# Node network on one core: counts loaded early and turned inside the first propagation, norms pipelined and reordered

## The diff under test

Counts are loaded in three parts while layer 3 ends (the space is that of weights and T1), and remain unscaled. The scaling is split: ACT multiplies the rows by dinv as it normalises them (RSD, NMD, or one more pass in the middle norm), and DVE multiplies by -dinv of the target as it takes a propagation's groups from PSUM. The turning of a counts tile follows one group each in the first propagation, and DVE instead of ACT copies it out. The norm before the propagation and the middle norm run in three batches beside the matmuls before them. In the layers the last batch's order is changed: low_T of row 3 comes at step 4 and ahead of row 4, the turn of the last tile comes ahead of its statistics, and WD is split in the next stage. The third network's WV is loaded and split later. The diff, cut to its core:

```diff
...
-        DENSE = view(aT3, P, NT, N)
+        CN = [view(aW + i * N if i < 6 else aT1 + (i - 6) * N, P, N) for i in range(NT)]
+        COUNT_PARTS = [(0, 3, view(aW, P, 3, N)), (3, 6, view(aW + 3 * N, P, 3, N)), (6, NT, view(aT1, P, 4, N))]
+        XR = view(aP + 2 * KC * D, P, 6, D)
+        W1 = [view(aP + k * KC * D, 128, KC * D) for k in (0, 1, 2, 0)]
...
-        CTS = [view(aW + (2 + k) * KC * D, P, N) for k in range(2)]
+        CTS = [view(aW + 6 * N, P, N), view(aP + 3 * KC * D, P, N)]
...
-            more = more or dict(res_in0=32)
+            more = more or dict(res_in0=32, res_in1=32)
...
-        norm_stage("pre1", "relu")
-        stage("dense", dense_ready=NT)
-        stage("prop1", grp_done=12, out_a=6, out_d=6)
+        norm_stage("pre1", "relu", batches=len(BATCHES), vs_ready=NT)
+        stage("prop1", grp_done=12, out_d=12)
...
-        norm_stage("mid1", "affine", gb_in=32)
-        stage("prop2", grp_done=12, out_a=6, out_d=6)
-        stage("conv2", w0_in=16, w1_in=16, w2_in=16, w4_in=16, w3_in=16, hi_ready=3, w_ready=3, upd_done=NT, x_upd=NT)
+        norm_stage("mid1", "affine", batches=len(BATCHES), gb_in=32, vs_ready=NT)
+        stage("prop2", grp_done=12, out_d=12)
+        stage("conv2", w0_in=16, w1_in=16, w2_in=16, w3_in=16, hi_ready=2, w_ready=2, upd_done=NT, x_upd=NT)
...
+            def load_counts(k):
+                a, b, dst = COUNT_PARTS[k]
+                load_tile(sp, dst, cnt_rows[a:b].rearrange("t p d -> p t d"), f"cnt_in{k}")
...
                 load(WD.raw, A["w0"][L, 5], "w5_in")
+                if L == LAYERS - 1:
+                    load_tile(sp, XR, x_tiles[:, 0:6, :], "res_in0")
                 wait(sp, S["upd_done"], t("upd_done"), NT)
+                if L == LAYERS - 1:
+                    load_counts(0)
...
                 else:
-                    load_tile(sp, V, A["x"].rearrange("(t p) d -> p t d", p=P), "res_in0")
+                    load_tile(sp, V[:, 6:NT, :], x_tiles[:, 6:NT, :], "res_in1")
+                    sp.wait_ge(S["dinv_out"], 16)
+                    load(DINVB, dinv_dram[:, :].rearrange("(o t) p -> o (t p)", o=1).to_broadcast([128, N]), "dinv_in")
+                    for k in (1, 2):
+                        load_counts(k)
...
-                if L == LAYERS - 1:
-                    sp.wait_ge(S["dinv_out"], 16)
-                    load(DINVB, dinv_dram[:, :].rearrange("(o t) p -> o (t p)", o=1).to_broadcast([P, N]), "dinv_in")
...
-            for k in range(NT // 2):
-                load_tile(sp, DENSE[:, 2 * k:2 * k + 2, :], cnt_rows[2 * k:2 * k + 2].rearrange("t p d -> p t d"), f"dense_in{k}")
-            wait(sp, S["oT_out"], at("dense")("oT_out"))
-            load(W[:, 0, :], A["w1"][0], "w0_in")
-            load(W[:, 1, :], A["w1"][1], "w1_in")
+            load(W1[0], A["w1"][0], "w0_in")
+            load(W1[1], A["w1"][1], "w1_in")
+            wait(sp, S["x_upd"], at("pre1")("x_upd"))
+            load(W1[2], A["w1"][2], "w2_in")
...
-            for k in range(2):
-                sp.wait_ge(S[f"ct_saved{k}"], 32 * NT // 2)
-            load(W[:, 2, :], A["w1"][2], "w2_in")
-            load(W[:, 3, :], A["w1"][3], "w3_in")
+            wait(sp, S["upd_done"], at("mid1")("upd_done"))
+            load(W1[3], A["w1"][3], "w3_in")
...
-            load(WV.raw, A["w2"][2], "w4_in")
...
                 load(xs_rows[i], X[:, i, :], "x_saved")
+            load(WV.raw, A["w2"][2], "w2_in")
...
+            def scaled(t, k):
+                a, b = BATCHES[k]
+                wait(v, S["std_ready"], t("std_ready"), k + 1)
+                step(v.reciprocal(RSTD[:, a:b], STD[:, a:b]))
+                v.tensor_tensor(RSD[:, a:b], RSTD[:, a:b], DINV[:, a:b], ALU.mult)
+                step(v.scalar_tensor_tensor(NMR[:, a:b], MV[:, a:b, 0], -1.0, RSTD[:, a:b], ALU.mult, ALU.mult))
+                v.tensor_tensor(NMD[:, a:b], NMR[:, a:b], DINV[:, a:b], ALU.mult).then_inc(S["rstd_ready"], 1)
...
+                    if i >= 2 and slope is not None:
+                        wait(v, S["vs_ready"], t("vs_ready"), i - 1)
...
-                    if not alone and d == LEAD + 1:
+                    if in_parts and not alone and d == LEAD + 1:
                         scales(t, 2, *BATCHES[2])
-                    if in_parts and d >= 2:
+                    if in_parts and d >= 2 and (alone or d != LEAD):
                         low_T(t, d - 2)
+                    if in_parts and not alone and d == LEAD - 1:
+                        low_T(t, d - 1)
                     if d < NT:
                         row(d)
...
+            def last_update(t, norm_at):
+                for i in range(NT):
+                    if i == NT - 1:
+                        scaled(norm_at, 1)
+                    wait(v, S[f"res_in{i // 6}"], t(f"res_in{i // 6}"), 32)
+                    step(v.tensor_tensor(X[:, i, :], X[:, i, :], XR[:, i, :] if i < 6 else V[:, i, :], ALU.add))
+                    wait(v, S["upd_done"], t("upd_done"), i + 1)
+                    v.tensor_tensor(X[:, i, :], X[:, i, :], bank(i % 4), ALU.add).then_inc(S["x_upd"], 1)
+                    if i:
+                        wait(v, S["x_upd"], t("x_upd"), i)
+                        o = v.bn_stats(BN[:, i - 1, :], X[:, i - 1, :])
+                    if i in (4, 8):
+                        step(o)
+                        statistics(norm_at, i // 4 - 1, *BATCHES[i // 4 - 1])
+                    if i == 5:
+                        scaled(norm_at, 0)
+                wait(v, S["x_upd"], t("x_upd"), NT)
+                step(v.bn_stats(BN[:, NT - 1, :], X[:, NT - 1, :]))
+                statistics(norm_at, 2, *BATCHES[2])
+                scaled(norm_at, 2)
+            def first_conv(t, t_norm):
+                row = norm_turns(t_norm, "affine", slope=0.01, in_parts=False)
+                for i in range(NT):
+                    wait(v, S["upd_done"], t("upd_done"), i + 1)
+                    v.tensor_copy(V[:, i, :], bank(i % 4)).then_inc(S["x_upd"], 1)
+                    wait(v, S["x_upd"], t("x_upd"), i + 1)
+                    o = v.bn_stats(BN[:, i, :], V[:, i, :])
+                    if i in (3, 7):
+                        step(o)
+                        statistics(t_norm, i // 4, *BATCHES[i // 4])
+                        scales(t_norm, i // 4, *BATCHES[i // 4])
+                    for d in {3: [0, 1], 4: [2], 5: [3], 7: [4, 5]}.get(i, []):
+                        row(d)
+                step(o)
+                statistics(t_norm, 2, *BATCHES[2])
+                row(6)
+                row(7)
+                scales(t_norm, 2, *BATCHES[2])
+                row(8)
+                row(9)
+            def take_scaled(t, counts=False):
+                g = 0
+                for j, (a, n) in enumerate(CHUNKS):
+                    for m in range(KC):
+                        wait(v, S["grp_done"], t("grp_done"), g + 1)
+                        v.tensor_tensor(T2[:, m, a:a + n], bank((g + 2) % 3, 128, n), DINVB[:, a:a + n], ALU.mult).then_inc(S["out_d"], 1)
+                        if counts and g < NT:
+                            turned_counts(g)
+                        g += 1
+            def turned_counts(i):
+                v.wait_ge(S["ct_done"], i + 1)
+                if i >= 2:
+                    v.wait_ge(S[f"ct_saved{i % 2}"], 32 * (i // 2))
+                v.tensor_copy(CTS[i % 2][:, 0:500], bank(3, P, 500))
+                v.tensor_copy(CTS[i % 2][:, 500:1000], bank(6, P, 500))
+                v.tensor_copy(CTS[i % 2][:, 1000:N], bank(7, P, 250)).then_inc(S["ct_out"], 1)
...
+                    if turn is not None and i == NT - 1:
+                        turn(i - LEAD)
...
-                        if i in (5, 9):
-                            scales(norm_at, i // 4 - 1, *BATCHES[i // 4 - 1])
-                        if i >= 5:
-                            turn(i - 5)
+                        if i == LEAD:
+                            scales(norm_at, 0, *BATCHES[0])
+                        if LEAD <= i < NT - 1:
+                            turn(i - LEAD)
+                        if i == NT - 2:
+                            scales(norm_at, 1, *BATCHES[1])
                     if i in split_after:
                         low_part(split_after[i], t, list(split_after).index(i))
...
+                    if j == 1:
+                        low_part(WD, t_down, 1)
...
-                update(at(f"wo.{L}"), X, split_after={4: WU, 6: WD}, norm_at=t, turn=turn)
-                up(at(f"up.{L}"), turn, None if last else WK, MERGE_AT[f"up.{L}"])
+                update(at(f"wo.{L}"), X, split_after={6: WU}, norm_at=t, turn=turn)
+                up(at(f"up.{L}"), turn, at(f"wo.{L}"), None if last else WK, MERGE_AT[f"up.{L}"])
...
                 if last:
-                    update(at(f"down.{L}"), X, residual=True)
+                    v.wait_ge(S["dinv_in"], 16)
+                    step(v.tensor_scalar(DINVB, DINVB, -1.0, None, ALU.mult))
```

(165 more changed lines are left out.)

13 lines of the change are left out of this document (4 added, 9 removed).

## The computation

```python
h = relu(layernorm(x)); x = x + net0(h)   # 4 layers: norm, attention, norm, MLP
h = relu(layernorm(x)); x = x + net1(h)
h = relu(layernorm(x)); x = x + net2(h)
h = relu(layernorm(x)); x = x + net3(h)

def net1(h):                              # the second network
    dinv = where(deg > 0, rsqrt(max(deg, 1)), 0)
    norm = -dinv[src] * dinv[dst]
    prop = lambda y: segment_sum(y[src] * norm[:, None], dst)
    y = h @ W1_0 + prop(h) @ W1_1 + b1
    y = leaky_relu(layer_norm(y, gamma, beta), 0.01)
    return y @ W2_0 + prop(y) @ W2_1 + b2
```

## Baseline

| what | value |
|---|---|
| median of three runs | 3446.47 us |
| the profiled execution, its own time | 3433.51 us |
| span of its profile | 3431.7 us |
| mean granted TensorE clock, share of full | 0.958 |
| PE busy | 3013.6 us, 88% |
| PE weight loads | 2283.7 us, 67% |
| DVE busy | 1625.7 us, 47% |
| ACT busy | 1057.4 us, 31% |
| POOL busy | 780.4 us, 23% |
| chain that ended last: PE, DVE, POOL, issue, DMA | 72%, 10%, 7%, 5%, 3% |

### Profiler output for the unedited kernel

The page is one execution under the profiler, slowest core; times in us unless marked ns, Lnnn a source line. Parts: engine busy times, 40 slices in busy tenths (PEclk is TensorE's granted clock), DMA queues, the critical chain, the costliest instruction groups (busy, mean ns, idle before and its releaser), DMA issues.

```text
span 3431.7 us, 40183 instructions
## 1 busy us (share of the span) xinstructions
PE 3013.6 (88%) x16396; PEld 2283.7 (67%) x16396; DVE 1625.7 (47%) x3073; ACT 1057.4 (31%) x1478; POOL 780.4 (23%) x532
## 2 busy tenths in 40 slices
PE   3878359989999889998899998698979899999998
PEld 3776248867788677887678876453537677776644
DVE  7895036555355563545635455103042555555422
ACT  0013036542354332443415433201121333333300
POOL 4888820012244220442203431100000000000000
PEclk9999779999999999999999999799989899999999
DMA  7432289631111110111101113600112554342030
GB/s 221 73 57 25 19 205 324 219 109 34 26 32 25 38 46 26 32 25 38 46 18 32 32 27 72 167 0 0 45 33 53 124 118 110 89 95 78 15 105 30
DMA packets 127249, 245.73 MB, mean 72 GB/s; under 512 B 81768, under 2 KB 83993, under 8 KB 121340
## 3 DMA queue, kind: packets, MB, share of 16 engines
q1 hardware_dynamic: 29341, 152.36, 16.1%
q0 software_dynamic: 91648, 64.84, 9.8%
q10 hardware_dynamic: 6078, 25.97, 2.1%
HBM read 160.81 MB, written 87.59 MB: 72 GB/s over the span
## 4 chain that ended last, share of the span: by engine, by line
PE 72%; DVE 10%; POOL 7%; issue 5%; DMA 3%; ACT 2%; POOLq 0%; SPq 0%; DVEq 0%; ACTq 0%
PE banks L1451 15%; PE banks L1468 13%; PE banks L1458 7%; PE banks L1389 7%; PE banks L1530 6%; POOL cnt_odd L516 4%; PE banks L1398 4%; PE banks L1399 3%; PE banks L1400 3%; PE banks L1408 3%; POOL cnt_tab L516 3%; PE banks L1409 3%; PE banks L1410 3%; DVE arena L805 2%; DMA ct_tab<-arena 1%
## 5 line engine op out<-in xcount | busy, mean ns | idle before, releaser
L1451 PE MATMUL banks<-arena 128*125 128x500 f32 (+3 forms) x1440 | 552.2, 519 | 18.7 <-ACT arena L1244 4.4
L1468 PE MATMUL banks<-arena 125*125 125x128 f32 (+1 forms) x4800 | 558.9, 272 | 0.0
L1468 PEld LDWEIGHTS banks<-arena 125*125 125x125 f32 x4800 | 543.0, 188 | 0.0
L805 DVE CUSTOM_DVE_ANT_0 arena<-banks,arena 125x1250 f32<-125x1250 f32 x240 | 427.6, 1782 | 9.3 <-issue 9.3
L1451 PEld LDWEIGHTS banks<-arena 128*125 128x125 f32 (+1 forms) x1440 | 250.6, 187 | 256.4 <-issue 249.7
L541 POOL DMA_INDIRECT bia_tab<-arena x160 | 198.6, 1241 | 922.7 <-DVE arena L781 880.0
L1458 PE MATMUL banks<-arena 125*125 125x125 f32 x2400 | 312.2, 278 | 101.9 <-ACT arena L1248 101.6
L1244 ACT ACTIVATE arena<-banks 125x750 f32<-125x750 f32 x240 | 191.0, 796 | 651.0 <-PE banks L1458 648.2
L1458 PEld LDWEIGHTS banks<-arena 125*125 125x125 f32 x2400 | 292.5, 190 | 133.3 <-ACT arena L1248 104.8
L1248 ACT ACTIVATE arena<-arena 125x1250 f32<-125x1250 f32 x240 | 320.7, 1336 | 88.9 <-DVE arena L808 88.5
L804 DVE MEMSET arena<- 125x1 f32 x240 | 14.2, 59 | 564.1 <-PE banks L1451 494.9
(11 more groups left out here) (225 smaller groups left out, 4363.5 us busy)
## 6 DMA issues: line engine op xcount, KB each, us to landing
bia_tab<-arena POOLq DMA_DIRECT2D x9, 5000.0 KB, 68.7
arena<-bia_tab SPq DMA_DIRECT2D x9, 4375.0 KB
arena<-in_w SPq DMA_DIRECT2D x32, 1024.0 KB, 5.3
arena<-lc_tab SPq DMA_DIRECT2D x30, 546.9 KB
arena<-key_dram SPq DMA_DIRECT2D x19, 500.0 KB, 4.3
cnt_tab<-arena ACTq DMA_DIRECT2D x1, 6187.5 KB, 28.8
cnt_odd<-arena ACTq DMA_DIRECT2D x1, 6187.5 KB, 44.4
cnt_tab<-cnt_odd POOLq DMA_DIRECT2D x10, 610.4 KB, 8.9
```

Source lines behind the costliest of these rows:

```text
L805: v.tensor_tensor_reduce(out=pairs(PR[:, n % 2, :]), in0=halves(n % 2), in1=add, scale=1.0, scalar=-3.0e38, op0=ALU.add, op1=ALU.max, accu ...
L1451: o = pe.matmul(hv[:, a:a + w, :], q, k[:, a * 250:(a + w) * 250], start=True, stop=True)
L1468: o = pe.matmul(bank(6 + i % 2)[:, h * dh:(h + 1) * dh], PT[:, n % 2, j * P:(j + 1) * P], V[:, j, h * dh:(h + 1) * dh], start=(j == 0), st ...
```

## On the chip

Run time went down by 3.5%.

The changed kernel takes 3324.32 us (median of four runs, 3322.56 to 3335.19) against 3447.43 us before (3446.31 to 3451.7): ratio 0.9647, 95% interval 0.9625 to 0.967, so 123 us or 3.5% faster. The forecast was 3354 us, between 3334 and 3382. It had the direction, and the time lies 10 us under the range.

What follows compares the result with a forecast made beforehand. The prediction took TensorE and the handovers between stages as the bound where the change acts. It summed 50 + 11 + 28 = 89 us, plus some clock, to 3446 - 92 = 3354 us, between 3334 and 3382.

Steps and rivals of the forecast that it cites:

- The entry into the second network: Layer 3's end to first propagation: gap and propagation fall from 151 to about 102 us; with layer 3's last update, 50 saved.
- The middle norm: Before the propagation's last product: six rows done under the convolution cut the wait from 25 to about 13 us, 11 saved.
- The layers: Seven layer borders and the third network's end: 6.8 us becomes about 2.2, eight at 4.6 give 37, counted as 28.
- The quarter that was to return: Next chunk after each border: about a quarter of the 37 us comes back as waits, leaving 28.
- 3 us of clock for the whole kernel: Whole kernel: some lost clock comes back, taking the saving from 89 to 92 us.
- The strongest way to a slower kernel: First propagation: ten stores at 16.4 us take 164 against 102; early loads delay layer 3's weights by 40; about 3455 us.

## Looking back

### Why the prediction was right in direction and too small

**What made the kernel faster.** Two things carry the 111 us between the two traces. The second network gave 68.4 us: the 66 us between layer 3 and the first propagation became none, at the price of a propagation 13 us longer, and a shorter middle norm gave another 14. And the stage borders of the layers, with the stages beside them, gave 44.5 us. Undone on their own, the layers' order costs 46.7 us (3371.03 against 3324.32), loading the counts behind the layer 31.0 us (3355.36), and turning them ahead of the propagation 32.7 us (3357.01). The last two are not parts of a sum: each alone opens the gap again.

**The entry into the second network: right.** Forecast: the propagation becomes 102 us against 151 for gap and propagation before, with about 2 us more from layer 3's last update, together 50. Measured: it starts with the layer's last matmul and takes 99.3 us against 65.8 + 86.1 before, 52.6 saved, and the update took 30.3 instead of 31.8 us. The propagation is under its 102 us since a turned tile took 1.09 us; the forecast had read 1.28 from a row of the third network's attention. It was both a load and a chain of stores. With late loads PE waited until 2117.3 for the last part; with the tiles turned in advance, the stores with two buffers set the pace, 43.1 us for ten tiles. Interleaved with groups of 8.4 us, neither shows: PE was busy 99.88 us of the 100 from 2085 on. That the counts stay unscaled was not undone alone. In the gap before, from 2134 to 2200, PE had waited 29.3 us for ScalarE's copies of the tiles and 7.7 for the load, and for none of VectorE's scaling, so the trace gives that part no share of the gap.

**The middle norm: right in kind, a little small.** Forecast 25 us down to 13, 11 saved. The wait for the last product fell from 25.2 to 14.4 us, and from the first convolution to the second the kernel won 14.0 us. With the first six rows taken late the same stretch took 18.3 us more, which is more than the change had won. The likely reason is that each row now also makes a round through ScalarE for its scaling, as the chain shows; that wasn't run apart.

**The layers: the term that was mis-sized.** The forecast took 4.6 us at each of eight borders, 37 in all, and then let a quarter return as waits at the next chunk of columns, leaving 28. The 4.6 was nearly right: a border went from 6.8 to 2.5 us, and TensorE's waits for low parts fell from 60.7 us with the old order to 25.1, which is 4.4 us at each of eight. The quarter that was to return did not: the waits fell by as much as the borders did, and TensorE's pause at the next chunk of the MLP stayed at 2.8 us, as before. What the stages beside the borders gave was left out altogether. With the old order put back the kernel took 46.7 us more; by trace 46.5 of it arose at the seven borders of the layers and 4.2 at the third network's, less 4.3 by which layer 0's attention happened to end earlier; that attention, which nothing here touches, took from 308.5 to 314.2 us over the eight traces.

The 46.5 us at seven borders, against 24.5 forecast for them, are made up as follows: the borders themselves 7 x 4.25 = 30; the attention's projections behind three of them 6.6 (62.9 to 63.7 us became 61.2); the update ahead of the MLP 4 (35.1 to 34.1 us, four times); the MLP's projections 1.6; the first tile of two of these updates, which had run at half clock, 3.0; and 1.5 at one border where the kernel with the old order happened to wait for a load.

**The clock was a missing part.** Before, the granted clock fell to 1.2 GHz for a short stretch behind each border and then returned to 2.4. In the 10 us window at one border into the MLP its mean was 0.73 with PE busy 4.24 us; after, it was 1.00 in the 20 us around that border, and one shorter fall came later (0.94 over the next 30 us). The kernel before with 20 useless matmuls at each border tells clock from wait. The wait at that border stayed 6.7 us, the clock stayed at 1.00, and the projections behind it took 35.1 instead of 36.9 us; those of layer 3's attention took 61.2 instead of 63.6, the same as in the kernel after. The Trainium skill (TensorE: Matmul & The Clock Gate, Part 1) says that "the default state is throttled, and activity releases the throttle", and the filled borders agree. Projections and first tiles together make 6.6 + 1.6 + 3.0 = 11 us; the first is shown to be the clock, the other two are only read as such from the traces. The forecast had 3 us of clock for the whole kernel.

**Which part of the layers' change it was.** Splitting the down weights later, so that VectorE is free ahead of the MLP, did nothing on balance: put back alone, the kernel took 3320.48 us. By trace the later split shortens each of four updates by 1.0 us, 4 in all; the MLP's projections behind them took 36.6 us in the change and 35.0 with the split put back, but that is the price of a short half-clock stretch that the kernel with the middle norm's rows taken late, whose layers are those of the change, did not have there (35.1 us). What worked is that row 3's low part no longer stands behind row 4 and the statistics, for on it hangs the first chunk of the next stage. The two steps of that, the low part ahead and the turn ahead of the statistics, weren't run apart.

**What was given back.** The third network's projections began 1.8 us less ahead than the second convolution: a 1 MB load of weights was moved behind the stores of the rows and now stands ahead of the load of this norm's factors, for which the chain waits 17.11 us. That wasn't forecast, nor tested alone. The third attention took 497.4 us against 491.5, which is the clock again (below).

**Sum.** 89 us forecast by terms, 111 between the traces: 21 more in the layers and at the third network's border (44.5 + 4.2 against 28), 7 more in the second network (68.4 against 61), 7 given back, 1 left over. The remaining 12 us of the 123 is spread of the executions: the profiled one of before was 13 us faster than the 3446 us from which the forecast's time was worked out, so with the 111 us of the traces alone that time would have come to 3335 us.

**The step that failed** is the layers' term, 28 us, where the kernel with the old order took 46.7 us more. Its discount of a quarter did not occur, so that eight borders gave 34 us. The stages beside them, put at nothing, gave 4 us in the updates and 11 in clock, where the forecast had 3 us of clock for the whole kernel. The strongest way to a slower kernel, stores of 16 us each inside the propagation, did not occur: once the loads were through, the stores landed in 5.3 to 6.4 us.

### What to carry to other kernels

At a stage border ask which single piece the next stage's first product needs, and let every engine make that piece ahead of everything else. The gain is the wait, 30 us here, and about a third as much again in clock that TensorE doesn't lose. A border that is longer in one kernel than in the next may be a load that came late by chance, so read its chain before you name a cause. Work with a slow partner of its own (a store, a copy) costs least when one piece of it follows each group of matmuls that outlasts it. Read the wait first, and don't discount it for a return that no row shows.

### What the runs showed of the hardware that was not expected

The time of one program spreads by up to 20 us, and goes with its mean granted clock: the kernel before took 3430.52 us at 0.959 and 3450.01 at 0.952. Between kernels, one place shows most of that. At the start of the third network's attention TensorE waits some 12 us for the biases in every kernel. The 62 us behind that, in the kernel before:

```profile
2659.00:2721.00 62.00, 49.82 (x282) 37.29 (x283) 29.75 (x46) 19.15 (x27) 0.00 (x0) 0.84 0.57 134
```

after:

```profile
2550.00:2612.00 62.00, 52.97 (x265) 39.80 (x266) 28.41 (x44) 18.89 (x26) 0.00 (x0) 0.76 0.48 110
```

and in the kernel with the rows taken late, which has the same attention:

```profile
2565.00:2627.00 62.00, 53.88 (x177) 39.90 (x178) 21.69 (x34) 12.66 (x18) 0.00 (x0) 0.50 0.34 79
```

At half clock it spent 62 x 2 x (1 - 0.84) = 20 us, 30 us and 62 us, and the whole attention took 491.5, 497.4 and 511.9 us: 1 us for each 2 at half clock. The work and the wait are the same, with PE busy 80 to 87% of these 62 us, so what lets the clock return sooner or later is not in the change; the runs don't show what it is. The Trainium skill (TensorE: Matmul & The Clock Gate, Part 1) calls the number of cold matmuls at a kernel's start "run-variable", since the monitor's window is free-running. Here a stretch in the middle of the kernel varies too, by some 40 us, and no run shows whether for the same reason. Differences of under 20 us between two such kernels should be read stage by stage.
